# Reordering a fused mixture-of-experts and attention kernel: identity turns, folded weights stored in pieces, attention's second product three tiles behind

## The diff under test

- In the opening, TensorE does ten transposes of the identity before it waits for the first load. SyncE turns the first tile of x before the last of the shared expert's weight loads, with the third tile's load right after; the second tile is turned after those loads, as before.
- The folded weights are stored in eight pieces of 256 KB, one at the end of each of SyncE's steps 1 to 8 of the shared expert, and the bias row in step 9, instead of two stores of 1 MB and the bias row ahead of step 0. ScalarE's wait for them moves from step 4 to the 21st chunk of expert weights.
- In attention, `weigh` of a tile stands after the scores three tiles on, not two. The turned probabilities have three buffers instead of two, and the rows `s` four. What follows `weigh` (combine, finish, store) moves with it, and the second half of `combine` is put behind `p_low`.
- Softmax of a batch's first tile is done before the evacuation of the last projection group, and the last batch takes its tiles in another order.

```diff
+            WARM_UP = 10
...
-                for n in range(1, 2 * NS):
-                    load_in(n)
+                load_in(1)
+                load_in(2)
+                turn_x16(sp, 0)
+                sp.dma_start(xb[0], X_FLAT[2 * P:3 * P, :]).then_inc(x_loaded[0], 16)
+                load_in(3)
...
-                for t in range(2):
-                    turn_x16(sp, t)
+                turn_x16(sp, 1)
...
-            def sync_stores(sp):
-                for m in range(2):
-                    sp.wait_ge(lo_done, made("product", m, KC - 1))
-                    sp.dma_start(folded[:, m * KC * 2 * D:(m + 1) * KC * 2 * D],
-                                 fold[:, m].rearrange("p c s d -> p (c s d)")).then_inc(fold_stored, 16)
-                sp.wait_ge(bias_made, 2)
-                sp.dma_start(bias_row.rearrange("(c p) -> p c", p=P), bias_v[:, :],
-                             allow_slow_non_contiguous=True).then_inc(bias_stored, 16)
+            def store_piece(sp, i):
+                if i < 2 * KC:
+                    m, n = i // KC, i % KC
+                    sp.wait_ge(lo_done, made("product", m, n))
+                    sp.dma_start(folded[:, i * 2 * D:(i + 1) * 2 * D],
+                                 fold[:, m, n].rearrange("p s d -> p (s d)")).then_inc(fold_stored, 16)
+                elif i == 2 * KC:
+                    sp.wait_ge(bias_made, 2)
+                    sp.dma_start(bias_row.rearrange("(c p) -> p c", p=P), bias_v[:, :],
+                                 allow_slow_non_contiguous=True).then_inc(bias_stored, 16)
...
                 pe.wait_ge(ident_ready, 1)
+                for _ in range(WARM_UP):
+                    pe.transpose(banks[7][:, 0:P], ident, ident)
...
                     fold_sync(sp)
-                    load_x(2)
                     for i in in_chunks(0)[:1]:
                         load_in(i)
-                    fold_stores(sp)
...
                         turn_h(2 * s)
+                        if s > 0:
+                            store_fold(sp, s - 1)
...
                     def in_high(i):
+                        if i == 20:
+                            act.wait_ge(fold_stored, 2 * KC * 16)
...
-                        if s == 4:
-                            act.wait_ge(fold_stored, 32)
...
+            LAST_ORDER = [1, 3, 5, 0, 7, 4, 2, 6]
+            WEIGH_GROUP = {0: -3, 1: -2, 3: -1}
+            S_AHEAD = 4
...
                     def turn_probs(t):
-                        u, k = t % 2, tile_of(t) + 1
-                        wait(sp, pv_done, t - 1)
+                        u, r, k = t % 2, t % 3, tile_of(t) + 1
+                        wait(sp, pv_done, t - 2)
...
-                            if g_ == 0 and b > 0:
-                                weigh(b * QT - 2)
-                            if g_ == 2 and b > 0:
-                                weigh(b * QT - 1)
+                            if g_ in WEIGH_GROUP and b > 0:
+                                weigh(b * QT + WEIGH_GROUP[g_])
...
-                            if n > 0:
-                                weigh(t - 1)
+                            if n > 1:
+                                weigh(t - 2)
+                    weigh(NT - 2)
                     weigh(NT - 1)
...
+                            if g_ == PG - 1:
+                                probs(b * QT)
+                                p_high(b * QT)
                             proj_high(b, g_)
```

More of the change, by code:

```diff
@@ L657, in vector @@
                 keep_bias()
-            return sync, sync_stores, gpsimd, tensor, banks_free, scalar, vector
+            return sync, store_piece, gpsimd, tensor, banks_free, scalar, vector
         def gate_up(pe, xt, weights, g_bank, u_bank, g_width=H, u_at=H):
@@ L731, in expert_stages @@
         def expert_stages(fold):
-            fold_sync, fold_stores, fold_gpsimd, fold_tensor, fold_banks_free, fold_scalar, fold_vector = fold
+            fold_sync, store_fold, fold_gpsimd, fold_tensor, fold_banks_free, fold_scalar, fold_vector = fold
             assert NT == KC * E and KC == 4 and HC == 3 and NS == 2
@@ L1537, in stage4 @@
             BEGIN_STEP, END_STEP = {1: 5, 3: 6, 5: 7}, {0: 4, 3: 5, 5: 6, 7: 7}
+            G_GROUP, G_STEP = {6: 0, 9: 1, 12: 2}, {0: 3, 1: 4, 3: 5, 5: 6, 7: 7}
+            WEIGH_GROUP = {0: -3, 1: -2, 3: -1}
             assert QT == 8 and NH == 2 and KC == 4 and TH == KC
@@ L1545, in stage4 @@
             X_AHEAD = 4
+            S_AHEAD = 4
             c = {}
-            for name, shape, dt in (("p", [S], F32), ("p16", [2 * S], F16), ("pt", [2 * QT, P], F16), ("f", [D], F32),
-                                    ("y0", [D], F32), ("y1", [D], F32), ("s", [D], F32), ("th", [D], F32),
+            for u in range(3):
+                c["pt", u], at = carve(at, [2 * QT, P], F16)
+            for name, shape, dt in (("p", [S], F32), ("p16", [2 * S], F16), ("f", [D], F32),
+                                    ("y0", [D], F32), ("y1", [D], F32), ("th", [D], F32),
                                     ("res", [D], F32), ("top", [1], F32), ("bias", [1], F32), ("inv", [1], F32),
@@ L1554, in stage4 @@
                 c["x", u], at = carve(at, [D], F32)
+            for u in range(S_AHEAD):
+                c["s", u], at = carve(at, [D], F32)
             g, at = carve(at, [QT, D], F32)
@@ L1577, in stage4 @@
             p_lo = sem("p_lo")
-            p_turned = [sem("p_turned0"), sem("p_turned1")]
+            p_turned = [sem(f"p_turned{u}") for u in range(3)]
             pv_done = sem("pv_done")
@@ L1596, in tile_of @@
             def tile_of(t):
-                return ORDER[t % QT]
+                return (ORDER if t < (B - 1) * QT else LAST_ORDER)[t % QT]
             def place(t):
@@ L1638, in turn_probs @@
                     def turn_probs(t):
-                        u, k = t % 2, tile_of(t) + 1
-                        wait(sp, pv_done, t - 1)
+                        u, r, k = t % 2, t % 3, tile_of(t) + 1
+                        wait(sp, pv_done, t - 2)
                         sp.wait_ge(p_hi, t + 1)
-                        sp.dma_start_transpose(c["pt", u][:, 0:k, :], c["p16", u][:, 0:k * P]).then_inc(p_turned[u], 16)
+                        sp.dma_start_transpose(c["pt", r][:, 0:k, :], c["p16", u][:, 0:k * P]).then_inc(p_turned[r], 16)
                         sp.wait_ge(p_lo, t + 1)
-                        sp.dma_start_transpose(c["pt", u][:, k:2 * k, :], c["p16", u][:, k * P:2 * k * P]
-                                               ).then_inc(p_turned[u], 16)
+                        sp.dma_start_transpose(c["pt", r][:, k:2 * k, :], c["p16", u][:, k * P:2 * k * P]
+                                               ).then_inc(p_turned[r], 16)
                     def pass_on(t):
@@ L1664, in early_part @@
                                 turn_x2(sp, t)
-                            if j < 2 and b > 0:
-                                pass_on(b * QT - 2 + j)
+                            if j < 3 and b > 0:
+                                pass_on(b * QT - 3 + j)
                             if j in (3, 4, 6):
@@ L1678, in _ @@
                                 load_shared(t + 2)
-                            if n > 1:
-                                pass_on(t - 2)
+                            if n > 2:
+                                pass_on(t - 3)
+                    pass_on(NT - 3)
                     pass_on(NT - 2)
@@ L1718, in finish @@
                         wait(pool, res_stored[u], t // 2 * 16)
-                        pool.tensor_tensor(c["res", u], c["s", u], c["x", t % X_AHEAD], ALU.add).then_inc(res_ready, 1)
+                        pool.tensor_tensor(c["res", u], c["s", t % S_AHEAD], c["x", t % X_AHEAD], ALU.add).then_inc(res_ready, 1)
                     pool.wait_ge(slot_rows_stored[0], (SLOT_TILES + 1) // 2 * 16)
@@ L1729, in _ @@
                                 mix(b * QT + BEGIN_GROUP[g_])
-                            if g_ == 3 and b > 0:
-                                finish(b * QT - 1)
+                            if g_ in WEIGH_GROUP and b > 0:
+                                finish(b * QT + WEIGH_GROUP[g_])
                         for n in range(QT):
@@ L1734, in _ @@
                                 mix(b * QT + BEGIN_STEP[n])
[L1735 to L1738, removed]
+                            if n > 2:
+                                finish(b * QT + n - 3)
+                    for t in range(NT - 3, NT):
+                        finish(t)
                 @block.tensor
@@ L1787, in weigh @@
                         i = tile_of(t)
-                        pe.wait_ge(p_turned[t % 2], (t // 2 + 1) * 32)
+                        pe.wait_ge(p_turned[t % 3], (t // 3 + 1) * 32)
                         wait(pe, s_made, t - 1)
@@ L1793, in weigh @@
                             for n, (a, r) in enumerate(PARTS):
```

(59 more changed lines are left out.)

## What the kernel has to compute

```python
xn = _layernorm(x, axis=-1)
s = _L0_attn_ref(xn, qkv, o_proj, gamma, beta)   # causal attention, its own layernorm, + residual
g = _silu(_L0_ffn_ref(xn, router_w, wg, wu, wd, sg, su, sd))
x = x + s * g

def _L0_ffn_ref(x, ...):
    gates = softmax(xf @ router_w.T)             # the two best of eight, renormalised
    routed = sum over experts of (silu(xf @ wg_e) * (xf @ wu_e) @ wd_e) * gate_e
    shared = silu(xf @ sg) * (xf @ su) @ sd
    return routed + shared
```

## Where the time went without the edit

| | us |
|---|---|
| median of 3 runs | 1183.19 (1182.62 to 1183.99) |
| the profiled execution | 1181.17 |
| its span | 1179.4 |
| TensorE matmul busy in the span | 1141.0 (97%) |
| the same from 785 us on, as 790 to 890, 890 to 985, 985 to 1080 | 95.95 of 100, 91.80 of 95, 92.93 of 95 |
| the same, 100 to 200 us (DMA engines 0.92 busy) | 100.00 of 100 |
| last matmul begins | 1168.90 |

### One profiled run, no edit

How to read it: one execution, slowest core, us unless ns; L and a number is a source line. 1 busy time by engine, 2 the same in 40 slices (tenths; PEclk the granted TensorE clock), 3 DMA queues, 4 the chain that set the end, 5 groups by cost and what they waited for, 6 DMA issues and landing times. The chain is left out here.

```text
span 1179.4 us, 21120 instructions
## 1 busy us (share of the span) xinstructions
PE 1141.0 (97%) x6598; PEld 627.2 (53%) x6599; DVE 575.2 (49%) x1168; ACT 471.7 (40%) x824; POOL 419.3 (36%) x659
## 2 busy tenths in 40 slices
PE   8699999999999999999999999999999999999995
PEld 4355555555555555555555555554444444444442
DVE  6676776676558421212212212212476476476476
ACT  5444434444322222322322322324654544645642
POOL 2253333332100122222222222213754754753753
PEclk9999999999999999999999999999999999999998
DMA  9979899899533588898987777876774766865363
GB/s 291 244 181 220 216 230 209 200 212 234 156 88 74 120 174 204 201 202 204 206 196 188 183 179 174 182 154 157 161 180 141 170 172 168 170 157 159 119 156 98
DMA packets 370594, 210.22 MB, mean 178 GB/s; under 512 B 308816, under 2 KB 322136, under 8 KB 370272
## 3 DMA queue, kind: packets, MB, share of 16 engines
q1 hardware_dynamic: 359696, 173.68, 64.0%
q0 software_dynamic: 10800, 35.69, 11.4%
q10 hardware_dynamic: 32, 0.02, 0.0%
HBM read 89.31 MB, written 46.01 MB: 115 GB/s over the span
## 5 line engine op out<-in xcount | busy, mean ns | idle before, releaser
L669 PE MATMUL pair<-arena 128*128 (+2 forms) x3240 | 506.1, 313 | 1.7 <-DMA arena<-arena 1.7
L669 PEld LDWEIGHTS pair<-arena 128*128 128x128 f16 x3240 | 316.2, 98 | 184.5 <-issue 2.7
L676 PE MATMUL bank<-arena 128*128 (+1 forms) x1215 | 286.0, 381 | 10.2 <-DMA arena<-arena 10.2
L676 PEld LDWEIGHTS bank<-arena 128*128 128x128 f16 x1215 | 118.9, 98 | 138.1 <-issue 11.8
L1515 DVE SCALAR_TENSOR_TENSOR arena<-pair,slot_unit,arena 128x352 f32<-128x352 f32 x71 | 41.4, 584 | 269.3 <-ACT arena L1431 201.7
L1431 ACT ACTIVATE arena<-pair,slot_unit 128x352 f32<-128x352 f32 x71 | 39.3, 553 | 205.7 <-PE pair L669 181.8
L1194 POOL COPY arena<-token_of 128x1 uint32 (+1 forms) x71 | 13.0, 183 | 279.8 <-issue 124.9
L1794 PE MATMUL bank<-arena 128*128 128x512 f16 x432 | 98.6, 379 | 6.7 <-DMA arena<-arena 6.7
L1781 PE MATMUL pair<-arena 128*128 128x512 f16 (+3 forms) x576 | 98.9, 326 | 2.5 <-ACT arena L1839 2.5
L1196 POOL DMA_INDIRECT arena<-xn_rows,arena x71 | 70.8, 998 | 55.6 <-POOL arena L1194 51.7
L1766 PE MATMUL bank<-arena 128*128 128x512 f16 x384 | 86.0, 379 | 1.6 <-PEq L1018 1.6
(11 more groups left out here) (184 smaller groups left out, 1183.5 us busy)
## 6 DMA issues: line engine op xcount, KB each, us to landing
slot_rows<-arena SPq DMA_DIRECT2D x71, 256.0 KB
arena<-in_L_attn_x_dram SPq DMA_DIRECT2D x64, 256.0 KB, 3.5
xn_rows<-arena SPq DMA_DIRECT2D x32, 260.0 KB, 2.5
shared_rows<-arena SPq DMA_DIRECT2D x32, 256.0 KB
arena<-shared_rows SPq DMA_DIRECT2D x32, 256.0 KB
out_dram<-arena SPq DMA_DIRECT2D x32, 256.0 KB, 2.4
arena<-in_L_ffn_wg_dram SPq DMA_DIRECT2D x32, 176.0 KB, 3.0
arena<-in_L_ffn_wu_dram SPq DMA_DIRECT2D x32, 176.0 KB, 3.2
```

What stands on the lines that cost most here:

```text
L669: last = pe.matmul(bank[:, 0:width], xt[:, a, c, :], weights(c, b, col, width), start=(c == 0 and i == 0), stop=(c == KC - 1 and i == 2))
L676: last = pe.matmul(bank[:, :], ht[:, a, c, :], weights(c, b), start=(start and c == 0 and i == 0), stop=(stop and c == HC - 1 and i == 2))
```

## Expected

The prediction took TensorE to bound the kernel, busy 1141.0 of 1179.4 us. Its terms, 8 + 1 + 8 - 2 = 15 us saved, gave 1168 us, range 1161 to 1178 us.

## Timing with the edit

Run time stayed within half a per cent, down by 0.46%.

The changed kernel takes 1179.22 us (median of 9 runs, 1176.54 to 1181.34) against 1183.41 us before; the ratio is 0.9954, 95% interval 0.9941 to 0.9967. It is faster by 4 to 5 us, a third of what was forecast, and lies above the range of 1161 to 1178 us.

A forecast was written before the change was run, and what follows sets the result against it.

The forecast's parts named there:

- the opening, which was to give 9 us: Opening: about 8 us back from the first down product's wait, 1 us from turning the first x tile earlier.
- may cost 1 to 2 us: Shared expert's ninth step: the bias store, moved there from the opening, may cost 1 to 2 us.
- the gap in the opening: First down product: 7.69 us wait plus slow matmuls, about 9.6 us, laid to two 1 MB stores and the bias store.
- as forecast, at 8 us: Attention: later second products, a third buffer and early softmax were to remove about 8 of 9.2 us of waits.
- the forecast 1 us: Before the first unit: turning the first tile of x earlier was to take most of a 1.71 us wait, 1 us.
- the 1 us set aside for them: Start of the kernel: ten identity turns save nothing and may delay the first turns by up to 1 us.
- The reading that the first turns ran at full clock: Start of the kernel: sixteen turns in 4.46 us were taken as full clock, so identity turns would save nothing.
- The way to slower that the forecast named: Shared expert: each of eight pieces makes a turned tile 2.5 us late, 20 us in all, 1188 us; slower 0.06.

## Looking back

### Why the prediction was wrong

The main cause is a store of 2 KB, the bias row. The forecast moved it out of the opening and priced it at 1 to 2 us where it was to land, and it costs 5 to 8 us there: with that store left out, the changed kernel takes 1171.3 instead of 1179.2 us, and with it moved on to step 28 1170.9 us, both within the range that was forecast. The rest of the miss, about as large, is the opening, which was to give 9 us and gives about 3.

- The failed step is the sentence that the bias store "may cost 1 to 2 us" in the ninth step. Its own landing time, 14.2 us for 2 KB, was in the profile of the kernel before, and the traffic beside it there fell to 33 GB/s. That was the warning that the gap would travel with it. In step 9 it landed in 10.2 us, 36 GB/s moved for 12 us, and SyncE took 7.93 us to issue one turn of x where 1.24 us is usual; the turn of hidden rows that had been split at 155.1 us was issued behind it, at 165.31 us. TensorE lost 9.4 us to the wait and the clock. With the store in step 28, where no x and no weights are loaded, it took 11.7 us, SyncE was not held, TensorE waited 0.82 us, and the kernel took 1170.9 us.
- Behind that stands a misreading of the gap in the opening, 7.69 us of waiting and 1.9 us at the lower clock. It was read as the queueing of turned hidden rows behind 2 MB of folded weights and the bias row together. The bias row alone made most of it: the first turn of hidden rows took 10.8 us to land behind all three, 4.6 us with only the bias store left out of the kernel before, and 2.8 us in the changed kernel. With the bias store gone, eight pieces or two stores of 1 MB make no difference that can be measured (0.9908 and 0.9905 of the time before).
- The gain in the opening, 9 us, failed too. TensorE's first down product did come 8.5 us earlier, but leaving the bias store out of the kernel before brought only about 3 us (ratio 0.9973, 0.9955 to 0.9991). Waits of 1.01, 2.39 and 0.86 us appeared in the next steps. In the changed kernel without the bias store TensorE likewise waits 2.20 us at 92 us. The first products of that unit end at 77.7 us, but ScalarE, which is first held for a normalised tile of x that VectorE had to wait for, comes to them at 82.22 us; the split ends at 86.5 us, and SyncE issues the turn at 88.71 us, behind a turn of x. While TensorE stood in the old gap such delays cost it nothing, and once it runs ahead it meets them: so the rows read, though no run takes these waits away alone. The changed kernel without the bias store is 3 us faster than the kernel with only the attention stage changed (1171.3 against 1174.4 us); that is the whole gain of the new opening, and the intervals of the two ratios overlap (0.9886 to 0.9930 and 0.9912 to 0.9955).
- The attention came out as forecast, at 8 us: with only that stage changed, the kernel took 1174.4 against 1182.33 us, 7.9 us less. The waits for turned probabilities are gone, as was said. But part of the agreement is chance. Two things were not foreseen: a last wait of 2.29 us for VectorE, with 1.7 us at the lower clock behind it, and an end of the kernel, behind the last matmul, that is 1.1 us shorter. The waits (9.2 us before, 2.9 us now), the clock and the end explain 5.7 of the 7.4 us between the two traces; the rest no row here assigns. The old order of the last batch does not bring more (1177.5 us, 0.9952 against 0.9954).
- The earlier turn of the first tile of x was worth more than the forecast 1 us. The first unit begins at 34.90 to 37.67 us in the five traces with the new opening and at 38.46 to 39.17 us in the three with the old one. Counted from the folding's first group of 24 products it is 1.9 to 2.5 us sooner in all of them, and its wait for data is gone.
- The identity turns neither save nor cost anything that shows: the first turns begin at 3.80 to 4.04 us with them and at 3.95 to 4.10 us without, so that the 1 us set aside for them was not needed. The reading that the first turns ran at full clock was wrong: the granted clock is given as 1.00 there, but the first sixteen turns took 4.46 us in the kernel before, and with the bias store left out of the changed kernel, behind the identity turns, eight of the second sixteen take 1.09 us. Sixteen turns take 2.98 us in the changed kernel, but the next sixteen wait for their load and begin at 9.38 us, as before at 9.34 us.
- The sum, by ratios to before: attention 7.8 us and opening 3.1 us less, the bias store in step 9 about 5.4 us more, together about 5.4 us less, where 15 us were forecast. These terms are differences of neighbouring runs, so they must add up; each is uncertain by 2 to 4 us. The way to slower that the forecast named, eight pieces that each delay a turned tile by 2.5 us, did not happen: eight pieces or two stores take the same time, and TensorE does not wait at all from 100 to 150 us, while the last pieces are stored.

### What to carry to other kernels

When a wait is to be removed by moving what stands ahead of it, look at each transfer's own landing time against its bytes: the one that takes 14 us for 2 KB takes its gap along. Here it cost nothing that shows where the issuing engine had little else to issue for the next ten microseconds; giving it another form was not tried. The 2 MB beside it held the first turn by 2 us, the 2 KB by 6 us. And a gap at the start of a stage is not worth its length where loads and turns follow closely behind TensorE: 9.6 us here gave back about 3.

### What the runs showed of the hardware

- A store of 512 floats as separate 4-byte words took 9.0 to 14.2 us to land over all traces, in three places. Other traffic crept meanwhile: 33 GB/s at the least in the opening, 36 GB/s over 12 us in step 9, where 227 GB/s are usual, and 28 GB/s in step 28, where the same stretch has 66 GB/s without the store. The DMA engines count as 0.77 to 0.79 busy in the last two. The Trainium skill, "DMA: Bandwidth & Descriptors", section "Specifications", puts the least transfer for full rate at 512 B and says that smaller ones are done by reading, changing and writing back. The landing times agree that separate words are slow; that this is how, no run here shows.
- Behind some short waits TensorE ran at its lower clock for a while: 21 matmuls in 6.38 instead of 4.70 us after a wait of 2.29 us at the end of the changed kernel, nine in 3.26 instead of 2.10 us after 2.39 us in the kernel before without its bias store. It did not always: behind the same wait of 2.29 us the 21 matmuls took 4.69 us in the changed kernel without the bias store. Behind waits of 0.82 and 1.41 us with the bias store in step 28 nine took the usual 2.12 us. The Trainium skill, "TensorE: Matmul & The Clock Gate", section "What's actually happening", says that "the default state is throttled, and activity releases the throttle"; the traces agree: in the changed kernel TensorE is busy throughout from 10 to 15 us at a granted clock of 0.50, and the clock is 1.00 from 16 us on.
- After the ten identity turns the granted clock was 0.50 from 10 to 15 us in the changed kernel, with TensorE having waited 0.57, 0.40 and 1.58 us in between, and the first product took 3.94 us. In the run with the bias store in step 28 the clock was 0.50 from 10 to 12 us, and the product, later, took 2.75 us; in the run with the bias store left out the clock was 1.00 there and the product took 2.75 us too. Without the identity turns it took 2.75 to 3.17 us in three traces. So the turns did not settle the clock for what followed.
